# Pauses between x-row gathers in the head, and VectorE sums of four tiles ahead of one column-sum matmul

## The chip, the cores and the metric

The kernel runs on one core of one Trainium2 chip. A core has five engines with queues of their own: TensorE (PE, matmuls), VectorE (DVE), ScalarE (ACT), GpSimd (POOL) and SyncE (SP, which issues most DMAs). The metric is the device time of one execution in microseconds (us), lower is better.

## The reference, cut to what matters

```python
h = relu(layernorm(x))                        # 12500 nodes x 128
h = concat([h[src], bcol[src], edge_attr], 1) # 212500 edges, bcol = 0
m = h @ W1 + b1                               # 212500 x 256
h = relu(bn(m))                               # mean and variance over all edges, per column
ssum = segment_sum(h, dst)                    # dst is sorted
agg = ssum / max(cnt, 1)[:, None]
h2 = relu(bn(concat([h_nodes, bcol, agg], 1) @ W2 + b2))
return x + relu(h2 @ W3 + b3)
```

The batch norm of m needs the sums over all edges of each of the 256 columns of m and of its squares before any edge can go on.

## The kernel before

Nodes are tiled in 25 blocks of 512, edges in 416 groups of 512 (four tiles of 128 edges side by side in the free dimension, so that one group of m is 128 partitions x 1024 floats; the last group has 20 edges). There are three stages.

**Head.** For each node block, SP loads x, VectorE makes the layernorm statistics, ScalarE the rows h, TensorE transposes them (`turn(b)`, line 1262, counted by `s_hT`), ScalarE copies the transpose, and TensorE multiplies by the node part of W1 (`table(b)`, line 1270). VectorE adds the bias (line 875), and SP writes the block of the table P1 to DRAM. Meanwhile POOL gathers x rows for 20 of the edge groups (8, 28, 48, ...) with four indirect DMAs per group (line 590); these groups don't use the table but are multiplied in the edge stage. Then POOL writes the constant `pick` (lines 601 and 604) and waits until the whole table is written.

**Edge stage.** POOL gathers the rows of the table for the four tiles of a group straight into one of seven m slots (line 615). TensorE multiplies the group's edge attributes (line 1344) into one of three PSUM buffers, VectorE adds the two (line 1045; line 1041 for the 20 groups), SP writes m to DRAM (`m_d`), ScalarE squares m into one of three q slots (line 703), and TensorE sums the columns of m and of its squares over the 128 partitions with a stationary of ones, 32 columns wide (`stats`, lines 1287 to 1290): four matmuls over 512 columns, each in its own quarter of the array, that add up in one PSUM bank over all groups. TensorE runs `stats` three groups behind the edge attributes. POOL overwrites an m slot when the group seven earlier is written to DRAM (`s_mw`) and summed (`s_st`). Every fourth group from 106 on, VectorE and TensorE also count edges per node (`count_rows`, `count_slots`, lines 997 to 1010 and 1303 to 1310). All engine queues are written out in program order; engines meet through counting semaphores only.

**Second pass.** m is read back from DRAM, clipped, and summed per node by matmuls with 0/1 matrices; the node network follows.

Of the kernel before, what the change touches and what calls it, by code (L numbers as in the profile page):

```python
# [15 lines left out]
M_SLOTS = 7  # L16
Q_SLOTS = 3
M2_SLOTS = 6
# [7 lines left out]
X_GROUPS = 20  # L26
X_FIRST = 8
LEAD = 3
COUNT_SETS = 2
# [6 lines left out]
def build(nc, x, src_main, src_tail, dst_main, dst_tail, dst, ea_main, ea_tail, W1, b1, g1, be1, W2, b2, g2, be2, W3, b3, out):  # L36
# [89 lines left out]
    with ExitStack() as ctx:  # L126
# [23 lines left out]

        taken = [1024 * (M_SLOTS + Q_SLOTS + EA_SLOTS)]

# [7 lines left out]
        q_s = [flat[:, 1024 * (M_SLOTS + i):1024 * (M_SLOTS + i + 1)] for i in range(Q_SLOTS)]  # L160
        ea_s = [flat[:, 1024 * (M_SLOTS + Q_SLOTS + i):1024 * (M_SLOTS + Q_SLOTS + i + 1)] for i in range(EA_SLOTS)]
        assert M_SLOTS >= ROW_SLOTS + 2 and ROW_SLOTS * BN_ <= 2048
        p1_s = [m_s[i].rearrange("p (t f) -> p t f", t=4) for i in range(ROW_SLOTS)]
# [55 lines left out]

        totals = mid[:, 0:L]  # L220
        diag = mid[:, 2 * L:3 * L].rearrange("p (h f) -> p h f", h=2)
# [82 lines left out]
        t_col = sb("t_col", [P, 2])  # L304
        pick = sb("pick", [P, 2])
        g1_col, be1_col = sb("g1_col", [P, 2]), sb("be1_col", [P, 2])
# [53 lines left out]
        s_near, s_slots, s_cntmax = sem("s_near"), sem("s_slots"), sem("s_cntmax")  # L360
        s_cnt = sem("s_cnt")
        s_st = sem("s_st")
        s_pick, s_half, s_tot, s_fin = sem("s_pick"), sem("s_half"), sem("s_tot"), sem("s_fin")
        s_eat = sem("s_eat")
# [202 lines left out]
        def _(pool):  # L567
# [19 lines left out]
            pool.wait_ge(s_idx, 16)  # L587
            for j, g in enumerate(xg_at):
                for k in range(GT):
                    pool.indirect_dma_start(  # L590
                        out=xg[j][:, k, :], out_offset=None, in_=x,
                        in_offset=bass.IndirectOffsetOnAxis(ap=idx[:, GT * g + k:GT * g + k + 1].bitcast(U32), axis=0),
                    ).then_inc(s_xg, 16)
# [6 lines left out]
            pool.wait_ge(s_slotno, GT)  # L600
            pool.memset(pick[:, :], 0.0).then_inc(s_pick, 1)
            pool.wait_ge(s_pick, 1)
            for i in range(4):
                pool.memset(pick[32 * i:32 * i + 1, i // 2:i // 2 + 1], 1.0 / E).then_inc(s_pick, 1)
            pool.wait_ge(s_ei, 48)
            table_written(pool)
            for g in range(NG):
                if g in xg_no:
                    continue
                s, r = g % M_SLOTS, rows(g)  # L610
                if g >= M_SLOTS:
                    pool.wait_ge(s_mw[s], 16 * (g // M_SLOTS))
                    pool.wait_ge(s_st, g - M_SLOTS + 1)
                for k in range(tiles(g)):
                    pool.indirect_dma_start(  # L615
                        out=m_s[s][0:r, k * L:(k + 1) * L], out_offset=None, in_=P1_d,
                        in_offset=bass.IndirectOffsetOnAxis(ap=idx[0:r, GT * g + k:GT * g + k + 1].bitcast(U32), axis=0),
                    ).then_inc(s_gat[s], 16)
# [8 lines left out]
            flag = pool.alloc_register("wide_pool")  # L627
            pool.wait_ge(s_pick, 5)
            pool.wait_ge(s_m, NG)
# [23 lines left out]
        def _(act):  # L653
# [44 lines left out]
            for g in range(NG):  # L698
                r, w = rows(g), tiles(g) * L
                act.wait_ge(s_m, g + 1)  # L700
                if g >= Q_SLOTS:
                    act.wait_ge(s_st, g - Q_SLOTS + 1)
                act.activation(q_s[g % Q_SLOTS][0:r, 0:w], m_s[g % M_SLOTS][0:r, 0:w], ACT.Square).then_inc(s_q, 1)  # L703
# [116 lines left out]
        def _(dve):  # L820
# [209 lines left out]
            def gathered_before(g):  # L1030

                return 16 * sum(tiles(i) for i in range(g % M_SLOTS, g + 1, M_SLOTS) if i not in xg_no)

            for g in range(NG):
                s, r, w = g % M_SLOTS, rows(g), tiles(g) * L
                dve.wait_ge(s_eam, g + 1)
                if g in xg_no:
                    if g >= M_SLOTS:
                        dve.wait_ge(s_mw[s], 16 * (g // M_SLOTS))
                        dve.wait_ge(s_st, g - M_SLOTS + 1)  # L1040
                    dve.tensor_tensor(m_s[s].rearrange("p (t f) -> p t f", f=L), ps_m[place_m[g]].rearrange("p (t f) -> p t f", f=L),
                                      b1_bc.unsqueeze(1).to_broadcast([P, GT, L]), ALU.add).then_inc(s_m, 1)
                else:
                    dve.wait_ge(s_gat[s], gathered_before(g))
                    dve.tensor_tensor(m_s[s][0:r, 0:w], ps_m[place_m[g]][0:r, 0:w], m_s[s][0:r, 0:w], ALU.add).then_inc(s_m, 1)  # L1045
                if g in ranges:
                    ranges[g]()
# [4 lines left out]
                if g + 7 in xg_no:  # L1052
                    gathered_scale(xg_no[g + 7])
            def use_counts(time):
                dve.tensor_scalar(cnt_s[:, 1, :], ps_cnt[0:NH, 0:P], 1.0, None, ALU.max).then_inc(s_cntmax, 1)
# [7 lines left out]
            dve.wait_ge(s_st, NG)  # L1063
            dve.tensor_copy(totals, ps_tot[:, 0:L]).then_inc(s_half, 1)
            dve.wait_ge(s_half, 1)
            dve.tensor_tensor(totals, totals, ps_tot[:, L:], ALU.add).then_inc(s_tot, 1)
            flag = dve.alloc_register("wide_dve")
# [185 lines left out]
        def _(pe):  # L1253
# [27 lines left out]
            def stats(g):  # L1281

                pe.wait_ge(s_q, g + 1)
                r, m, q = rows(g), m_s[g % M_SLOTS], q_s[g % Q_SLOTS]
                last = GF - 1
                if g < GF:
                    pe.matmul(ps_tot[0:32, :], ones[:, 0:32], m[:, 0:2 * L], start=(g == 0), stop=False, skip_group_check=True)  # L1287
                    pe.matmul(ps_tot[32:64, :], ones[:, 0:32], m[:, 2 * L:], start=(g == 0), stop=(g == last), skip_group_check=True)  # L1288
                    pe.matmul(ps_tot[64:96, :], ones[:, 0:32], q[:, 0:2 * L], start=(g == 0), stop=False, skip_group_check=True)  # L1289
                    ins = pe.matmul(ps_tot[96:128, :], ones[:, 0:32], q[:, 2 * L:], start=(g == 0), stop=(g == last), skip_group_check=True)  # L1290
                else:
                    pe.matmul(ps_tot[0:32, 0:L], ones[0:r, 0:32], m[0:r, 0:L], start=False, stop=True, skip_group_check=True)
                    ins = pe.matmul(ps_tot[64:96, 0:L], ones[0:r, 0:32], q[0:r, 0:L], start=False, stop=True, skip_group_check=True)
                ins.then_inc(s_st, 1)

# [34 lines left out]
            for g in range(NG):  # L1330
# [31 lines left out]
            stats(NG - 3)  # L1362
            stats(NG - 2)
            stats(NG - 1)
            pe.wait_ge(s_tot, 1)
            pe.wait_ge(s_pick, 5)
# [211 lines left out]
```

## Time and profile before

| | us |
|---|---|
| median of three runs (range) | 3232.75 (3218.81 to 3233.07) |
| profiled execution, time | 3233.77 |
| profiled execution, span from first to last instruction | 3231.9 |
| PE busy in the span | 2463.5 (76%) |
| POOL busy | 1768.8 (55%) |
| DVE busy | 1392.6 (43%) |
| ACT busy | 970.3 (30%) |

A row of the profile gives a source line, an engine, an operation with output and inputs, how many there were, their busy time and mean duration, and then the idle time of the engine just before them with what ended it. "issue" is time in which the engine waited for nothing that the profile shows; "remote" is a wait that was ended by a semaphore whose sender had already finished some time before. PE is the matmul itself, PEld the load of its weights. A float32 matmul appears as two matmul records.

### The profile page before, as it was taken

To read this page: it belongs to the slowest core of one execution; us is meant where nothing else is said; L and a number is where in the kernel's file an instruction comes from. 1 tells how busy PE (TensorE), PEld (TensorE's weight loads), DVE (VectorE), ACT (ScalarE), POOL (GpSimd) and SP (SyncE) were. 2 spreads that over 40 slices of the span, in tenths; PEclk is the share of its full clock that TensorE was granted. 3 is DMA by queue.
4 is the path that set the end of the run, shared out by engine and by line. 5 is a ranking of instruction groups with operands and counts; after the bars stand their busy time and mean duration, and the time that the engine had idled before them with its cause. 6 is when DMAs were issued, how large, how long until landed. Compare 5 with 4: busy or idle time off the path is not lost. (4 is left out here: it accounts for less than half of the span.)

```text
span 3231.9 us, 34294 instructions
## 1 busy us (share of the span) xinstructions
PE 2463.5 (76%) x12138; PEld 914.4 (28%) x12138; DVE 1392.6 (43%) x2298; ACT 970.3 (30%) x1601; POOL 1768.8 (55%) x1850
## 2 busy tenths in 40 slices
PE   1467766774877677777786787778767999999998
PEld 1331222121222222222222222222212433444448
DVE  2432222233333332333232332323323889988878
ACT  1332212221222221222122121212212655655546
POOL 7246666665666666666666666666665222222220
PEclk6788887787888788888787888888877999999999
DMA  6356665664756666666666666666655899999965
GB/s 181 123 187 211 211 219 194 218 235 159 249 195 231 199 215 218 216 209 220 216 201 211 219 211 214 214 211 216 214 195 193 304 346 349 344 345 341 344 234 160
DMA packets 270622, 740.85 MB, mean 229 GB/s; under 512 B 46391, under 2 KB 98661, under 8 KB 270448
## 3 DMA queue, kind: packets, MB, share of 16 engines
q1 hardware_dynamic: 189152, 525.28, 45.5%
q0 software_dynamic: 78432, 212.46, 21.5%
q8 instruction: 99, 1.62, 0.2%
q10 hardware_dynamic: 2864, 0.86, 0.1%
q14 instruction: 75, 0.61, 0.1%
HBM read 501.63 MB, written 236.81 MB: 228 GB/s over the span
## 5 line engine op out<-in xcount | busy, mean ns | idle before, releaser
L615 POOL DMA_INDIRECT sums<-P_d,late x1581 | 1517.7, 960 | 849.2 <-issue 455.2
L1045 DVE TENSOR_TENSOR sums<-psum,sums 128x1024 f32<-128x1024 f32 x396 | 480.1, 1220 | 1514.4 <-remote 884.8
L1344 PE MATMUL psum<-late,sums 128*128 128x512 f32 x1660 | 947.1, 685 | 225.8 <-issue 162.9
L703 ACT ACTIVATE sums<-sums 128x1024 f32<-128x1024 f32 x416 | 437.9, 1054 | 1730.6 <-remote 1042.9
L1287 PE MATMUL psum<-sums,ones 128*32 128x512 f32 x830 | 488.9, 668 | 95.5 <-issue 62.8
L1344 PEld LDWEIGHTS psum<-late,sums 128*128 128x128 f32 x1660 | 314.4, 209 | 853.8 <-issue 740.4
L1290 PE MATMUL psum<-sums,ones 128*32 128x512 f32 x830 | 499.0, 679 | 53.3 <-issue 52.5
L1289 PE MATMUL psum<-sums,ones 128*32 128x512 f32 x830 | 494.6, 675 | 40.8 <-issue 39.9
L1288 PE MATMUL psum<-sums,ones 128*32 128x512 f32 x830 | 491.1, 671 | 34.1 <-issue 32.8
L1088 DVE TENSOR_TENSOR late<-late,psum 128x1024 f32<-128x1024 f32 (+1 forms) x407 | 481.6, 1211 | 35.5 <-DMA late<-m_d 34.0
L644 POOL TENSOR_TENSOR late<-dst_f,iota 128x384 f32<-128x384 f32 (+1 forms) x139 | 115.1, 829 | 379.7 <-PE psum L1456 375.9
L1456 PE MATMUL psum<-late 128*32 128x256 f32 x3250 | 253.8, 390 | 25.1 <-DVE late L1088 23.7
L1287 PEld LDWEIGHTS psum<-sums,ones 128*32 128x32 f32 x830 | 62.1, 112 | 400.2 <-issue 310.4
L1437 PE MATMUL psum<-sums,W2s 128*128 128x512 f32 (+1 forms) x300 | 164.1, 631 | 0.0
L1303 PE MATMUL psum<-late 128*98 128x128 f32 x278 | 54.1, 322 | 128.7 <-DVE late L1010 79.6
L1456 PEld LDWEIGHTS psum<-late 128*32 128x32 f32 x3250 | 67.6, 108 | 215.2 <-DVE late L1088 161.4
L624 POOL TENSOR_TENSOR sums<-sums,mid 128x1024 f32<-128x1024 f32 (+1 forms) x25 | 58.2, 2326 | 112.6 <-ACT mid L739 105.3
L792 ACT ACTIVATE mid<-psum 128x256 f32<-128x256 f32 x139 | 53.4, 384 | 204.9 <-PE psum L1456 204.8
L1467 PE MATMUL psum<-late,mid 128*128 128x128 f32 x556 | 99.2, 301 | 0.0
L1270 PE MATMUL psum<-late,nodes 128*128 128x256 f32 x196 | 58.0, 448 | 54.0 <-ACT nodes L683 28.3
L1290 PEld LDWEIGHTS psum<-sums,ones 128*32 128x32 f32 x830 | 63.5, 113 | 110.8 <-issue 110.7
L1303 PEld LDWEIGHTS psum<-late 128*98 128x98 f32 x278 | 42.9, 193 | 172.2 <-DVE late L1010 97.7
(206 smaller groups left out, 2046.5 us busy)
## 6 DMA issues: line engine op xcount, KB each, us to landing
m_d<-sums SPq DMA_DIRECT2D x415, 512.0 KB
late<-m_d SPq DMA_DIRECT2D x406, 512.0 KB, 5.4
sums<-in_ea_main SPq DMA_DIRECT2D x103, 512.0 KB
sums<-P_d,late POOLq DMA_INDIRECT x1581
P_d<-sums SPq DMA_DIRECT2D x24, 512.0 KB, 2.9
nodes<-in_x SPq DMA_DIRECT2D x24, 256.0 KB
late<-in_x SPq DMA_DIRECT2D x24, 256.0 KB, 3.1
out<-late SPq DMA_DIRECT2D x24, 256.0 KB, 2.4
```

The costliest lines, as they stand in the source:

```text
L615: pool.indirect_dma_start(out=m_s[s][0:r, k * L:(k + 1) * L], out_offset=None, in_=P1_d, in_offset=bass.IndirectOffsetOnAxis(ap=idx[0:r, G ...
L644: pool.tensor_tensor(sel[:, s % SEL_SLOTS, 0:n, :], dst_f[:, s * SG * GT:s * SG * GT + n].unsqueeze(2).to_broadcast([P, n, SPAN]), iota[:, ...
L703: act.activation(q_s[g % Q_SLOTS][0:r, 0:w], m_s[g % M_SLOTS][0:r, 0:w], ACT.Square).then_inc(s_q, 1)
L1045: dve.tensor_tensor(m_s[s][0:r, 0:w], ps_m[place_m[g]][0:r, 0:w], m_s[s][0:r, 0:w], ALU.add).then_inc(s_m, 1)
L1088: return dve.tensor_tensor(v, v, ps_T[0:r, :].unsqueeze(1).to_broadcast([r, nt, L]), ALU.max)
L1287: pe.matmul(ps_tot[0:32, :], ones[:, 0:32], m[:, 0:2 * L], start=(g == 0), stop=False, skip_group_check=True)
L1288: pe.matmul(ps_tot[32:64, :], ones[:, 0:32], m[:, 2 * L:], start=(g == 0), stop=(g == last), skip_group_check=True)
L1289: pe.matmul(ps_tot[64:96, :], ones[:, 0:32], q[:, 0:2 * L], start=(g == 0), stop=False, skip_group_check=True)
L1290: ins = pe.matmul(ps_tot[96:128, :], ones[:, 0:32], q[:, 2 * L:], start=(g == 0), stop=(g == last), skip_group_check=True)
L1344: ins = pe.matmul(ps_m[place_m[g]][:, 2 * i * L:2 * (i + 1) * L], ea[:, i * P:(i + 1) * P], W1c[:, :], start=True, stop=g not in xg_no, sk ...
L1437: ins = pe.matmul(ps_n[unit % 2][:, 0:n], W2s[:, k, c * P:(c + 1) * P], v[:, c0:c0 + n], start=(k == 0), stop=(k == 2))
L1456: ins = pe.matmul(ps_slot[s % 2][j * SPAN:(j + 1) * SPAN, :], sel[0:r, s % SEL_SLOTS, i * GT + k, :], m2_of(g)[0:r, k * L:(k + 1) * L], st ...
```

## The change

In the head POOL now waits for transposed node blocks before some of its x-row groups. In the edge stage VectorE gets two reduces per group, one group behind its add: the four tiles of m are added into 256 columns, and the four tiles of the squares into another 256. TensorE's four column-sum matmuls per group become one over these 512 columns, four groups behind the edge attributes. The slots of m and q are now released by VectorE's reduces (`s_sum`) and no more by TensorE's sums (`s_st`). There are two q slots and three buffers of sums. At the end, totals are one copy of one partition and four matmuls against a 1x1 `pick`.

```diff
-Q_SLOTS = 3
+Q_SLOTS = 2
+TILE_SUMS = 3
+SUMS_BEHIND = 4
+X_BEHIND = {5: 3, 9: 7, 13: 13, 17: 20}
...
+        tile_sums = [flat[:, taken[0] - 2 * GE:taken[0] - GE], flat[:, taken[0] - GE:taken[0]], mid[:, 0:2 * L]]
-        totals = mid[:, 0:L]
+        totals = mid[0:1, 0:2 * L]
...
             for j, g in enumerate(xg_at):
+                if j in X_BEHIND:
+                    pool.wait_ge(s_hT, min(X_BEHIND[j], NB))
                 for k in range(GT):
                     pool.indirect_dma_start(
...
-            pool.memset(pick[:, :], 0.0).then_inc(s_pick, 1)
-            pool.wait_ge(s_pick, 1)
-            for i in range(4):
-                pool.memset(pick[32 * i:32 * i + 1, i // 2:i // 2 + 1], 1.0 / E).then_inc(s_pick, 1)
+            pool.memset(pick[:, :], 1.0 / E).then_inc(s_pick, 1)
...
                     pool.wait_ge(s_mw[s], 16 * (g // M_SLOTS))
-                    pool.wait_ge(s_st, g - M_SLOTS + 1)
+                    pool.wait_ge(s_sum, 2 * (g - M_SLOTS + 1))
...
                 if g >= Q_SLOTS:
-                    act.wait_ge(s_st, g - Q_SLOTS + 1)
+                    act.wait_ge(s_sum, 2 * (g - Q_SLOTS + 1))
...
+            def sum_tiles(g):
+
+                r, w, o = rows(g), tiles(g) * L, tile_sums[g % TILE_SUMS]
+                if g >= TILE_SUMS:
+                    dve.wait_ge(s_st, g - TILE_SUMS + 1)
+                dve.wait_ge(s_m, g + 1)
+                dve.tensor_reduce(o[0:r, 0:L], m_s[g % M_SLOTS][0:r, 0:w].rearrange("p (t f) -> p f t", f=L),
+                                  AX.X, ALU.add).then_inc(s_sum, 1)
+                dve.wait_ge(s_q, g + 1)
+                dve.tensor_reduce(o[0:r, L:], q_s[g % Q_SLOTS][0:r, 0:w].rearrange("p (t f) -> p f t", f=L),
+                                  AX.X, ALU.add).then_inc(s_sum, 1)
+
...
+                if g:
+                    sum_tiles(g - 1)
                 if g in ranges:
                     ranges[g]()
...
+            sum_tiles(NG - 1)
...
-            dve.tensor_copy(totals, ps_tot[:, 0:L]).then_inc(s_half, 1)
-            dve.wait_ge(s_half, 1)
-            dve.tensor_tensor(totals, totals, ps_tot[:, L:], ALU.add).then_inc(s_tot, 1)
+            dve.tensor_copy(totals, ps_tot[0:1, :]).then_inc(s_tot, 1)
...
-                pe.wait_ge(s_q, g + 1)
...
-                    pe.matmul(ps_tot[0:32, :], ones[:, 0:32], m[:, 0:2 * L], start=(g == 0), stop=False, skip_group_check=True)
-                    pe.matmul(ps_tot[32:64, :], ones[:, 0:32], m[:, 2 * L:], start=(g == 0), stop=(g == last), skip_group_check=True)
-                    pe.matmul(ps_tot[64:96, :], ones[:, 0:32], q[:, 0:2 * L], start=(g == 0), stop=False, skip_group_check=True)
-                    ins = pe.matmul(ps_tot[96:128, :], ones[:, 0:32], q[:, 2 * L:], start=(g == 0), stop=(g == last), skip_group_check=True)
...
+                pe.wait_ge(s_sum, 2 * (g + 1))
+                r = rows(g)
+                pe.matmul(ps_tot[0:32, :], ones[0:r, 0:32], tile_sums[g % TILE_SUMS][0:r, :], start=(g == 0), stop=(g == GF),
+                          skip_group_check=True).then_inc(s_st, 1)
...
-                if g >= 3:
-                    stats(g - 3)
+                if g >= SUMS_BEHIND:
+                    stats(g - SUMS_BEHIND)
...
             for h in range(2):
-                ins = pe.matmul(ps_fin[:, h, :], totals[:, h * P:(h + 1) * P], pick[:, :], start=True, stop=True)
+                for v in range(2):
+                    ins = pe.matmul(ps_fin[:, h, v:v + 1], totals[:, v * L + h * P:v * L + (h + 1) * P], pick[:, :],
+                                    start=True, stop=True)
```

## Rows read from the trace of the kernel before

**Rows 1.** Busy us by stage: window, its length, engines' busy (instructions), clock, DMA, GB/s.

```profile
40.00:110.00 70.00, 9.50 (x24) 6.65 (x24) 7.88 (x37) 4.67 (x11) 50.61 (x61) 0.52 0.30 92
...
187.00:2465.00 2278.00, 1669.06 (x5844) 510.25 (x5846) 672.81 (x1189) 477.82 (x531) 1507.77 (x1571) 0.82 0.63 211
2465.00:3232.00 767.00, 719.77 (x5997) 347.36 (x5990) 648.73 (x820) 437.21 (x933) 182.20 (x175) 0.98 0.85 301
```

**Rows 2.** Costliest groups: the table gathers; busy, mean ns, then idle before.

```profile
L615 POOL DMA_INDIRECT sums<-P_d,late x1581 | 1517.7, 960 | 849.2 <-issue 455.2
```

**Rows 3.** POOL's waits, 187 to 2465 us: total us, times, longest.

```profile
POOL sums L615 <- remote: 253.8, 90, 5.9
POOL sums L615 <- DMA P_d<-sums: 76.2, 1, 76.2
POOL sums L615 <- PE psum L1290: 63.5, 44, 15.4
```

**Rows 4.** POOL's timeline at a stop: start, duration, in brackets idle before.

```profile
1459.31 0.95 POOL L615 DMA_INDIRECT sums<-P_d,late  x1 [0.30 <-issue]
1463.16 0.94 POOL L615 DMA_INDIRECT sums<-P_d,late  x1 [2.91 <-PE psum L1290]
```

**Rows 5.** TensorE's timeline, column sums of one group, then edge attributes.

```profile
1434.60 0.62 PE L1287 MATMUL psum<-sums,ones 128*32 128x512 f32 x1
...
1435.05 0.59 PE L1287 MATMUL psum<-sums,ones 128*32 128x512 f32 x1
...
1435.60 1.99 PE L1344 MATMUL psum<-late,sums 128*128 128x512 f32 x4
```

**Rows 6.** TensorE's timeline in a slow stretch.

```profile
1538.04 1.01 PE L1287 MATMUL psum<-sums,ones 128*32 128x512 f32 x1 [0.17 <-issue]
...
1545.04 1.01 PE L1288 MATMUL psum<-sums,ones 128*32 128x512 f32 x1 [1.79 <-issue]
...
1549.23 1.01 PE L1289 MATMUL psum<-sums,ones 128*32 128x512 f32 x1 [1.08 <-issue]
```

**Rows 7.** VectorE's waits, 187 to 2465 us.

```profile
DVE sums L1045 <- remote: 884.8, 126, 19.4
```

**Rows 8.** POOL's timeline in the head: first and last of the 80 x-row gathers.

```profile
5.76 1.17 POOL L590 DMA_INDIRECT sums<-in_x,late  x1 [2.81 <-DMA late<-in_src_main]
...
104.60 0.94 POOL L590 DMA_INDIRECT spare<-in_x,late  x1 [0.30 <-issue]
```

**Rows 9.** VectorE's timeline in the head.

```profile
71.13 1.29 DVE L875 TENSOR_TENSOR sums<-psum,late 128x512 f32<-128x512 f32 x2 [25.26 <-remote]
```

**Rows 10.** TensorE's timeline in the head: transposes of blocks 2, 4, 6, 11 and 24.

```profile
31.70 1.11 PE L1262 MATMUL psum<-ident,sums 128*128 128x128 f32 x4 [7.53 <-issue]
...
74.47 0.90 PE L1262 MATMUL psum<-ident,sums 128*128 128x128 f32 x3 [15.60 <-issue]
...
121.46 1.12 PE L1262 MATMUL psum<-ident,sums 128*128 128x128 f32 x4 [1.80 <-ACT sums L676]
...
141.26 0.60 PE L1262 MATMUL psum<-ident,sums 128*128 128x128 f32 x4
...
179.09 0.40 PE L1262 MATMUL psum<-ident,sums 128*128 128x128 f32 x2 [0.40 <-ACT sums L676]
```

**Rows 11.** VectorE's groups by form: reduces, strided operands, contiguous operands; mean ns.

```profile
L899 DVE TENSOR_REDUCE rng<-sums 128x5 f32<-128x1920 f32 x1 | 2.1, 2144 | 0.0
L971 DVE SCALAR_TENSOR_TENSOR off_n<-sums,slot_no 32x139 f32<-32x139 f32 x4 | 1.8, 456 | 0.1
L973 DVE TENSOR_SCALAR late<-sums,slot_no 32x139 f32<-32x139 f32 x4 | 1.3, 328 | 0.0
L967 DVE TENSOR_REDUCE sums<-sums 128x139 f32<-128x556 f32 x1 | 0.7, 709 | 0.0
L856 DVE SCALAR_TENSOR_TENSOR late<-sums,bcol,late 128x256 f32<-128x256 f32 x1 | 0.5, 484 | 0.0
L1081 DVE TENSOR_SCALAR mid<-ident,t_col 128x128 f32<-128x128 f32 x2 | 0.5, 282 | 0.0
```

More of the change, by code:

```diff
@@ L149, in n1_rows @@
             return sums[:, 0, c0 - BN_:c0 - BN_ + n] if b else spare[:, 0:n]
-        taken = [1024 * (M_SLOTS + Q_SLOTS + EA_SLOTS)]
+        taken = [1024 * (M_SLOTS + Q_SLOTS + EA_SLOTS) + 2 * GE]
         def early(cols, parts=P):
@@ L161, in build @@
         ea_s = [flat[:, 1024 * (M_SLOTS + Q_SLOTS + i):1024 * (M_SLOTS + Q_SLOTS + i + 1)] for i in range(EA_SLOTS)]
+        tile_sums = [flat[:, taken[0] - 2 * GE:taken[0] - GE], flat[:, taken[0] - GE:taken[0]], mid[:, 0:2 * L]]
+        assert len(tile_sums) == TILE_SUMS and 2 * L == GE
         assert M_SLOTS >= ROW_SLOTS + 2 and ROW_SLOTS * BN_ <= 2048
@@ L304, in build @@
         t_col = sb("t_col", [P, 2])
-        pick = sb("pick", [P, 2])
+        pick = sb("pick", [1, 1])
         g1_col, be1_col = sb("g1_col", [P, 2]), sb("be1_col", [P, 2])
@@ L361, in build @@
         s_cnt = sem("s_cnt")
+        s_sum = sem("s_sum")
         s_st = sem("s_st")
-        s_pick, s_half, s_tot, s_fin = sem("s_pick"), sem("s_half"), sem("s_tot"), sem("s_fin")
+        s_pick, s_tot, s_fin = sem("s_pick"), sem("s_tot"), sem("s_fin")
         s_eat = sem("s_eat")
@@ L627, in _ @@
             flag = pool.alloc_register("wide_pool")
-            pool.wait_ge(s_pick, 5)
+            pool.wait_ge(s_pick, 1)
             pool.wait_ge(s_m, NG)
@@ L1039, in _ @@
                         dve.wait_ge(s_mw[s], 16 * (g // M_SLOTS))
-                        dve.wait_ge(s_st, g - M_SLOTS + 1)
+                        dve.wait_ge(s_sum, 2 * (g - M_SLOTS + 1))
                     dve.tensor_tensor(m_s[s].rearrange("p (t f) -> p t f", f=L), ps_m[place_m[g]].rearrange("p (t f) -> p t f", f=L),
@@ L1281, in stats @@
             def stats(g):
-                pe.wait_ge(s_q, g + 1)
-                r, m, q = rows(g), m_s[g % M_SLOTS], q_s[g % Q_SLOTS]
-                last = GF - 1
-                if g < GF:
-                    pe.matmul(ps_tot[0:32, :], ones[:, 0:32], m[:, 0:2 * L], start=(g == 0), stop=False, skip_group_check=True)
-                    pe.matmul(ps_tot[32:64, :], ones[:, 0:32], m[:, 2 * L:], start=(g == 0), stop=(g == last), skip_group_check=True)
-                    pe.matmul(ps_tot[64:96, :], ones[:, 0:32], q[:, 0:2 * L], start=(g == 0), stop=False, skip_group_check=True)
-                    ins = pe.matmul(ps_tot[96:128, :], ones[:, 0:32], q[:, 2 * L:], start=(g == 0), stop=(g == last), skip_group_check=True)
[L1291 to L1294, printed above, removed]
+                pe.wait_ge(s_sum, 2 * (g + 1))
+                r = rows(g)
+                pe.matmul(ps_tot[0:32, :], ones[0:r, 0:32], tile_sums[g % TILE_SUMS][0:r, :], start=(g == 0), stop=(g == GF),
+                          skip_group_check=True).then_inc(s_st, 1)
             def sets_of(q):
@@ L1361, in _ @@
                     pe.transpose(psum[0:2 * GC, 7, 0:P], rng[:, :], ident[:, :]).then_inc(s_rngT, 1)
-            stats(NG - 3)
-            stats(NG - 2)
-            stats(NG - 1)
+            for g in range(NG - SUMS_BEHIND, NG):
+                stats(g)
             pe.wait_ge(s_tot, 1)
-            pe.wait_ge(s_pick, 5)
+            pe.wait_ge(s_pick, 1)
             pe.wait_ge(s_m, NG)
             for h in range(2):
-                ins = pe.matmul(ps_fin[:, h, :], totals[:, h * P:(h + 1) * P], pick[:, :], start=True, stop=True)
+                for v in range(2):
+                    ins = pe.matmul(ps_fin[:, h, v:v + 1], totals[:, v * L + h * P:v * L + (h + 1) * P], pick[:, :],
+                                    start=True, stop=True)
             ins.then_inc(s_fin, 1)
```

## The prediction

> **What bounds the kernel now.** First the busy time by stage [rows 1]. Three stages follow each other: a head up to 187 us, in which the table P1 of multiplied node rows is made; the edge stage, 187 to 2465 us, 2278 us for 416 groups or 5.48 us each; and the second pass, 767 us. In the second pass TensorE is busy for 720 of 767 us and its code is not edited, so I cost it at nothing. In the edge stage no engine is full: TensorE 1669, POOL 1508, VectorE 673 of 2278 us. So something waits, and the next views say who.
>
> POOL's group of table gathers [rows 2] has 1581 instructions with 1517.7 us busy and 455.2 us of "issue" between them: (1517.7 + 455.2) / 1581 = 1.248 us per gather, 1973 us in all. That is the floor of the edge stage as long as POOL issues these gathers, 4.74 us per group over 416. The stage is 2278 - 1973 = 305 us longer, and the list of POOL's waits in that stage [rows 3] has about that: 253.8 + 63.5 us in 134 stops, put down to "remote" and to TensorE's column sums of line 1290 (the 76.2 us are the wait for the table in the head). A gather of group g waits for two things, the write of m of group g-7 to DRAM and the column sums of group g-7. In POOL's timeline [rows 4] a run of gathers 1.25 us apart breaks off, and the next comes 2.91 us late, released by line 1290. So what the edge stage loses, it loses mostly to late news of TensorE's column sums.
>
> Why is a TensorE that has 27% of idle time late? Where it runs well [rows 5], the column sums take 1434.60 to 1435.60, 1.00 us, and the whole group about 3. But TensorE has stretches [rows 6] in which its instructions come one at a time, 1.08 to 1.79 us of "issue" apart: six passes of lines 1287 to 1289 that run side by side elsewhere take 11 us there (1538.04, the first, to 1549.23). The granted clock is 0.82 over the stage [rows 1]. VectorE has the same trouble by another road: of its idle time before the add, 884.8 us are "remote", once 19.4 us long [rows 7].
>
> In the head the same shows more strongly while POOL gathers x rows without a break, from 5.76 to 105.5 us [rows 8]: between 40 and 110 us TensorE is busy for 9.50 of 70 us, VectorE for 7.88 [rows 1], and VectorE's addition for table block 1 waits 25.26 us [rows 9]. Once the gathers are over, transposes of node blocks (line 1262) follow at (179.09 - 141.26) / 13 = 2.91 us per block, thirteen of them [rows 10].
>
> **The change, part by part.** *Column sums.* TensorE's four column-tiled matmuls become one over 512 columns. Beside each other, the four take 1.00 us; one after another, two passes of one of them would take about that too (the 1.00 consists of a first pass of all four, 0.45, and a second, 0.55). I cost TensorE's busy elapsed time at no change. What falls is the number of instructions: 5844 matmul records in the stage are 14 per group [rows 1], 8 of them column sums; after the change 2 of 8 remain, so 8 per group, 57%. If the slow stretches come by the number of instructions that TensorE has to be given, they and POOL's stops fall by 43%: 305 x 0.43 = 131 us. Bounds: nothing, if they come by time, and 305 us, if the floor is reached. POOL's release and ScalarE's move from TensorE's semaphore to VectorE's.
>
> *VectorE's two reduces.* Each takes 128x1024 to 128x256. Contiguous reduces took 709 ns for 556 elements and 2144 for 1920 [rows 11]: 1.052 ns per element and 124 ns fixed, so 1.20 us for 1024. But here neighbouring reads are 1 KB apart, and no reduce in the trace reads so. Two instructions do read every fourth float. Line 973, one input, took 328 ns for 139; the like contiguous line 1081 took 282 for 128, so 294 for 139; the extra is 34 ns, 0.24 per element, which makes 1.45 us for 1024. Line 971, two inputs of which one is strided, took 456; line 856 by 484 for 256 gives 361 for 139; the extra is 95 ns, 0.68 per element, or 1.90 us. If every element took twice as long, it would be 2.28 us. The reduce has one input, so I take 1.45 and keep 1.20 and 2.28 as ends. The Trainium skill ("Advanced Engine Details and Errata", section "SBUF Cachelines") says that SBUF is read at full rate only where two accesses fall on one line of 16 bytes; every read of these reduces leaves the line, and lines 971 and 973 agree that this costs something, 973 that it is not a doubling. By that rule the slow rival below gets its weight.
>
> VectorE has 673 / 416 = 1.62 us of work per group now. With two reduces it has 4.02 (at 1.20), 4.52 (at 1.45), 5.42 (at 1.90) or 6.18 us (at 2.28), against POOL's 4.74. So at the value I take, the reduces lie hidden behind the gathers, with 0.2 us per group to spare; that cover is gone at 1.56 us per reduce. Behind the reduces of group g-1 stands the counting of slots, and the add of g+1; the reduces wait for the squares of g-1, which ScalarE makes during the add of g. But a VectorE that has been kept waiting for TensorE (19.4 us once) makes up little per group. Therefore I don't give the change the whole 131 us, but two thirds: **-90 us in the edge stage**. ScalarE with two q buffers instead of three waits for the reduce of two groups ago, which is released before its own input is there: nothing. The shorter tail (one copy, four tiny matmuls, four memsets fewer on an idle POOL) is some 2 us at most and lost in the rest.
>
> *Waits in the head.* POOL stops before gathers of x group 5, 9, 13 and 17 until blocks 3, 7, 13 and 20 are transposed. Queued behind it are only gathers that are used in the edge stage, and POOL waits 76.2 us for the table anyway [rows 3]: that hides the pauses. The sum is: 5.8 us start, 80 x 1.248 = 100 us of gathers, the blocks that aren't transposed during a burst at 2.91 each, a recovery per pause, and 8 us from the last transpose (179) to the first table gather (187). Burst one passes three blocks by 31.70 now. Afterwards only one block or so in 20 us: the fifth comes at 74.47 [rows 10]. If each later burst of 16 passes two blocks and each of five recoveries costs 3 us (the stop of 2.91 us in rows 4): 106 + (22 - 8) x 2.91 + 15 + 8 = 170, so -17. Three blocks and 2.5 us give 156 (-31). The worst is the recovery as it is now, from 105.5 to the transpose at 121.46, 16 us, in each of the five with 0.8 blocks: 106 + 55 + 80 + 8 = 249 (+62). I take **-20 us**.
>
> Sum: 3233.8 us of the profiled run (span 3231.9) - 90 - 20 = 3124. The median, 3232.75, lies 1 us lower: **3123 us**.
>
> **Rivals.** *VectorE becomes the bound* (slower). It decides from 1.56 us per reduce. At 1.90, 416 x 5.42 = 2255 us, plus waits of 0.3 us a group (125) that nothing makes up: 2380, +102 - 20, so 3315. At 2.28, 416 x 6.18 = 2571 plus nothing to 125: +293 to +418, 3500 to 3630. For it: line 971 and the stride of 1 KB. Against it: line 973, whose operand count is that of the reduce.
>
> *The late semaphore stays, at another place.* VectorE's add waits for TensorE's multiplication of the group's edge attributes, whose news comes late too [rows 7], and the reduces stand behind the add. POOL then stops for VectorE in place of TensorE, as long and as often; the edge stage gains 0 to 30, and with the head -31 to +30 the time is 3170 to 3262. For it: the 884.8 us. Against: POOL is up to six groups, some 28 us, ahead of the add, more than the longest lateness.
>
> *POOL reaches its floor.* All 305 us go but 20 to 60: 3233 - 265 - 20, so 2930 to 2990. Against it: with no stops, the stretches in which TensorE crawls have nothing that ends them, as in the head.
>
> **How the numbers follow.** Forecast (3020 to 3190 us) 0.45; VectorE bound at about 1.9 us per reduce 0.15, at about 2.3 us 0.13; lateness moved 0.18; POOL's floor 0.09. A measurement of this kernel tells about 0.5% from no change, 16 us. Faster: 0.45 + 0.09 + 0.05 of the lateness case = 0.59. Same: 0.09 of it and 0.01 of the 1.9 us case = 0.10. Slower: 0.04 + 0.14 + 0.13 = 0.31. The range 2970 to 3330 leaves out the 2.3 us case and part of the floor case, 0.18; the likeliest case's own range is 3020 to 3190.
>
> **What would show it.** The reduces' mean time says at once which case holds: under 1.56 us or over. If I am right, POOL's waits in the edge stage fall from 317 to about 220 us and name VectorE; TensorE's slow stretches come about half as often; the first table gather starts between 156 and 185 us; the second pass stays at 767 us. I am wrong if VectorE is over nine tenths busy from 187 us on with POOL stopping every group, if POOL's stops stay as they were with VectorE idle on "remote", or if each pause in the head is followed by a crawl of 10 us and more.

## The result and the profile after

The changed kernel takes 3345.26 us (median of ten runs, 3328.19 to 3360.53) where the one before takes 3232.24: 1.0348 of its time, 95% interval 1.0321 to 1.0376. The forecast was 3123 us, faster, with a range up to 3330; it was wrong. It came nearest to the rival "VectorE becomes the bound", which stood at 3315 us with a chance of 0.15.

First the table gathers, which mark the stages: one row per kernel, with min, median and max of the duration in ns and the starts of the first and the last.

```profile
L620 POOL DMA_INDIRECT sums<-P_d,late x1581: 911/946/2038, 148.8 to 2543.6; - x198
```

Before, they ran from 187.4 to 2477.1 us. So the profiled execution (span 3326.2, before 3231.9) is made of: a head 38.6 us shorter; 2394.8 us from the first gather to the last in place of 2289.7, 105.1 longer; and 782.6 us after the last gather in place of 754.8, 27.8 longer, most of it the groups that VectorE still has to add and sum when POOL is through. -38.6 + 105.1 + 27.8 = +94.3 (the profiled execution, 3327.97 us, is one of the shorter ones of its kernel; the medians are 113 us apart). The end of the sums is marked by the copy of the totals, first before, then after: 7.4 us behind the last gather, then 33.2.

```profile
L1064 DVE COPY mid<-psum x1: 425/425/425, 2484.5 to 2484.5; 128x256 f32<-128x256 f32 x1
```

```profile
2576.77 0.68 DVE L1085 COPY mid<-psum 1x512 f32<-1x512 f32 x1 [1.81 <-PE psum L1304]
```

The head is right in kind. POOL's stops ahead of x-row gathers are these (start, duration, in brackets the stop):

```profile
34.75 0.94 POOL L598 DMA_INDIRECT sums<-in_x,late  x1 [3.76 <-remote]
...
57.94 0.94 POOL L598 DMA_INDIRECT sums<-in_x,late  x1 [3.52 <-remote]
...
87.30 0.94 POOL L598 DMA_INDIRECT sums<-in_x,late  x1 [7.65 <-PE psum L1281]
...
119.19 0.94 POOL L598 DMA_INDIRECT sums<-in_x,late  x1 [12.22 <-PE psum L1281]
```

27 us of stops, hidden in what was a wait of 76.2 us for the table [rows 3] and is one of 14.0 now. Between 40 and 110 us TensorE is busy for 37.55 us where it was for 9.50 [rows 1]:

```profile
40.00:110.00 70.00, 37.55 (x158) 29.48 (x156) 35.75 (x143) 27.86 (x71) 43.30 (x44) 0.80 0.55 175
...
187.00:2465.00 2278.00, 1481.16 (x3285) 481.76 (x3283) 2049.52 (x1941) 458.72 (x505) 1420.05 (x1496) 0.81 0.61 202
```

The second row is the stretch of time that was the edge stage before: VectorE, third pair, is busy for 2049.52 of 2278 us, before for 672.81. Its groups by form, over the whole execution, say what with (busy us, mean ns, idle before; 138 more of each line write to the third buffer, at 1916 and 1884 ns):

```profile
L1045 DVE TENSOR_REDUCE sums<-sums 128x256 f32<-128x1024 f32 x277 | 530.5, 1915 | 89.9 <-remote 74.3 <-issue 8.4 <-PE psum L1304 7.2
L1048 DVE TENSOR_REDUCE sums<-sums 128x256 f32<-128x1024 f32 x277 | 521.9, 1884 | 0.0
```

A reduce takes 1.90 us, not the 1.45 of the forecast. And POOL's waits in that stage now name VectorE's second reduce:

```profile
POOL sums L620 <- DVE sums L1048: 223.3, 63, 17.7
POOL sums L620 <- DVE mid L1048: 120.8, 34, 10.5
```

344 us in 97 stops where "remote" and TensorE's sums made 317 in 134 [rows 3]. That is not yet the 105 us. Over the whole execution the "issue" time ahead of the table gathers grows by 84 us, from 455.2 [rows 2] to 538.9:

```profile
POOL sums L620 <- issue: 538.9, 1480, 2.8
```

An ordinary gap between two gathers is 0.30 us. Between 300 and 2300 us POOL has 84 gaps of over 0.6 us that are put down to "issue", 105 us in all, where the kernel before has 8, with 12 us. Of these 84, 67 end 0.74 to 0.76 us after a reduce of line 1048, as all 60 gaps of that size do that are put down to this line. So most of them are stops for VectorE too. The 105 us are then 38 of named stops (355 in all, before 318) and 84 of "issue", less 16 of shorter gathers. Of whatever name, POOL's gaps over 0.6 us are 144 in these 2000 us, 405 us together; before they were 78, with 280.

For TensorE the "issue" time ahead of its column sums falls from 62.8 + 39.9 + 32.8 + 52.5 = 188 us in the four lines to 43.5 + 19.4 = 63 us in the one. There are 784 of these records in place of 3268, though, so it is no less per record. Beside that, TensorE now waits longer for VectorE's counting, the result of which lines 1303 (before) and 1314 (after) multiply; these are the rows after and then before:

```profile
L1304 PE MATMUL psum<-sums,ones 128*32 128x512 f32 x524 | 324.9, 707 | 116.9 <-DVE sums L1048 73.3 <-issue 43.5
L1304 PE MATMUL psum<-mid,ones 128*32 128x512 f32 x260 | 163.7, 717 | 63.5 <-DVE mid L1048 43.8 <-issue 19.4
L1314 PE MATMUL psum<-late 128*98 128x128 f32 x278 | 78.1, 432 | 469.4 <-issue 270.4 <-DVE late L1015 199.0
```

```profile
L1303 PE MATMUL psum<-late 128*98 128x128 f32 x278 | 54.1, 322 | 128.7 <-DVE late L1010 79.6 <-issue 49.0
```

All 41 of the gaps over 0.6 us ahead of line 1314 that are put down to "issue" between 300 and 2300 us end 0.05 or 0.06 us behind VectorE's line 1015.

### The profile page after: what moved, and what is told of

It is laid out like the page before. It is cut to its first block, busy times and chain, and to the rows that moved or that the text cites. A ratio compares the mean times of both kernels' runs of the same rounds, so it can differ in the third digit from the quotient of the medians.

```text
span 3326.2 us, 30559 instructions
## 1 busy us (share of the span) xinstructions
PE 2352.1 (71%) x9650; PEld 908.5 (27%) x9650; DVE 2881.1 (87%) x3129; ACT 975.1 (29%) x1601; POOL 1754.3 (53%) x1846
## 4 chain that ended last, share of the span: by engine, by line
DVE 38%; PE 31%; issue 20%; another core or an unknown queue 7%; DMA 4%; ACT 1%; DVEq 0%; SPq 0%; POOL 0%; POOLq 0%
DVE sums L1048 11%; DVE sums L1062 9%; PE psum L1355 7%; PE psum L1449 6%; PE psum L1468 6%; DVE mid L1048 6%; DVE sums L1045 5%; PE psum L1304 4%; DMA late<-m_d 3%; DVE mid L1045 2%; PE psum L1548 2%; PE psum L1479 2%; PE psum L1407 1%; PE psum L1314 1%
## 5 line engine op out<-in xcount | busy, mean ns | idle before, releaser
L620 POOL DMA_INDIRECT sums<-P_d,late x1581 | 1501.5, 950 | 908.2 <-issue 538.9
L1045 DVE TENSOR_REDUCE sums<-sums 128x256 f32<-128x1024 f32 x278 | 530.9, 1910 | 89.9 <-remote 74.3
L1355 PEld LDWEIGHTS psum<-late,sums 128*128 128x128 f32 x1660 | 326.9, 219 | 797.8 <-issue 664.9
L1048 DVE TENSOR_REDUCE sums<-sums 128x256 f32<-128x1024 f32 x278 | 522.3, 1879 | 0.0
L1304 PE MATMUL psum<-sums,ones 128*32 128x512 f32 x556 | 346.8, 711 | 146.8 <-DVE sums L1048 91.4
L1314 PE MATMUL psum<-late 128*98 128x128 f32 x278 | 78.1, 432 | 469.4 <-issue 270.4
L1045 DVE TENSOR_REDUCE mid<-sums 128x256 f32<-128x1024 f32 x138 | 264.4, 1916 | 58.8 <-remote 48.2
L1048 DVE TENSOR_REDUCE mid<-sums 128x256 f32<-128x1024 f32 x138 | 260.0, 1884 | 0.0
L1304 PE MATMUL psum<-mid,ones 128*32 128x512 f32 x276 | 174.3, 719 | 76.5 <-DVE mid L1048 53.5
L1314 PEld LDWEIGHTS psum<-late 128*98 128x98 f32 x278 | 55.0, 264 | 525.2 <-issue 304.9
L1304 PEld LDWEIGHTS psum<-sums,ones 128*32 128x32 f32 x556 | 41.0, 115 | 348.7 <-issue 195.0
L598 POOL DMA_INDIRECT sums<-in_x,late x76 | 74.0, 974 | 51.9 <-issue 21.6
```

Of the source, the lines that this page charges most:

```text
L620: pool.indirect_dma_start(out=m_s[s][0:r, k * L:(k + 1) * L], out_offset=None, in_=P1_d, in_offset=bass.IndirectOffsetOnAxis(ap=idx[0:r, G ...
L1045: dve.tensor_reduce(o[0:r, 0:L], m_s[g % M_SLOTS][0:r, 0:w].rearrange("p (t f) -> p f t", f=L), AX.X, ALU.add).then_inc(s_sum, 1)
L1048: dve.tensor_reduce(o[0:r, L:], q_s[g % Q_SLOTS][0:r, 0:w].rearrange("p (t f) -> p f t", f=L), AX.X, ALU.add).then_inc(s_sum, 1)
L1304: pe.matmul(ps_tot[0:32, :], ones[0:r, 0:32], tile_sums[g % TILE_SUMS][0:r, :], start=(g == 0), stop=(g == GF), skip_group_check=True).the ...
L1314: ins = pe.matmul(ps_cnt[0:NH, 0:P], slot_row[:, i, 0:NH], slot_col[:, i, :], start=(s == 0), stop=(s == NS - 1), skip_group_check=True)
L1355: ins = pe.matmul(ps_m[place_m[g]][:, 2 * i * L:2 * (i + 1) * L], ea[:, i * P:(i + 1) * P], W1c[:, :], start=True, stop=g not in xg_no, sk ...
```

## The experiments

All ratios are to the kernel before, run on the same chip. "The kernel before with the pauses" serves as the base without the reduces.

### The two halves apart

```diff
-X_BEHIND = {5: 3, 9: 7, 13: 13, 17: 20}
+X_BEHIND = {}
```

> The changed kernel without the pauses in the head. Theory: the pauses and the reduces don't touch each other; the first table gather goes back from 148.8 to about 187 us, the edge stage stays 2428 us long, so 3345 + 38 = 3383 us. Rival: what the head gains is lost again in the edge stage, because VectorE sets its end in any case; then about 3345 us.

3375.1 us, 1.0462 (1.0422 to 1.0501).

```diff
+X_BEHIND = {5: 3, 9: 7, 13: 13, 17: 20}
             for j, g in enumerate(xg_at):
+                if j in X_BEHIND:
+                    pool.wait_ge(s_hT, min(X_BEHIND[j], NB))
```

> The kernel before with the pauses in the head alone. Theory: the first table gather comes at about 149 instead of 187 us and the rest is as it was, 3232 - 38 = 3194 us. Rival: the head is shorter, but the edge stage loses as much, about 3232 us.

3189.06 us beside 3226.99 for the kernel before on that chip, 0.9869 (0.9833 to 0.9904), with the first table gather at 145.7 us. So the pauses are worth 30 to 38 us on either kernel and are not given back later. All of the loss belongs to the other half of the change, the reduces and what came with them: 3345 - 3189 = 156 us.

### What a reduce costs, and what the edge stage makes of a cheaper one

```diff
-                dve.tensor_reduce(o[0:r, 0:L], m_s[g % M_SLOTS][0:r, 0:w].rearrange("p (t f) -> p f t", f=L),
+                dve.tensor_reduce(o[0:r, 0:L], m_s[g % M_SLOTS][0:r, 0:w].rearrange("p (f t) -> p f t", f=L),
```

(the same in the reduce of the squares; the sums are then of other columns)

> The changed kernel with each reduce over four neighbouring floats in place of four floats 1 KB apart: as many elements in and out, but the sums are of other columns. Theory (the distance of the reads costs the time): the reduces take 1.20 us instead of 1.90, VectorE has about 4.0 us of work per group, POOL stops much less, and the time falls below 3232 us; to about 3100 if POOL's stops fall to half, about 2960 if POOL reaches its floor. Rival (a reduce of four costs its 1.90 us however it reads, for its 256 results): 1.90 us and 3345 us. Second rival: 1.20 us, but VectorE now waits for TensorE's late semaphores, and the time is 3200 us and more.

The reduces fall to 1.21 us, so the distance of the reads costs 0.69 us each. But the time is 3276.34 us, 1.0161 (1.0108 to 1.0215). The second rival has it: of the 156 us, 69 are the distance of the reads, and 87 remain with reduces that leave VectorE a third of its time. The groups of VectorE between 300 and 2300 us show what it does there:

```profile
L1062 DVE TENSOR_TENSOR sums<-psum,sums 128x1024 f32<-128x1024 f32 x334 | 405.7, 1215 | 175.8 <-remote 131.2 <-issue 29.6 <-PE psum L1355 14.7
L1045 DVE TENSOR_REDUCE sums<-sums 128x256 f32<-128x1024 f32 x235 | 284.2, 1209 | 292.6 <-remote 258.9 <-PE psum L1304 25.7 <-issue 8.1
```

It waits, "remote", for semaphores whose senders are done. One stop of POOL in that kernel, in order of time:

```profile
1556.54 1.04 PE L1304 MATMUL psum<-mid,ones 128*32 128x512 f32 x2
...
1558.66 0.94 POOL L620 DMA_INDIRECT sums<-P_d,late  x1 [0.30 <-issue]
1562.80 1.22 DVE L1045 TENSOR_REDUCE sums<-sums 128x256 f32<-128x1024 f32 x1 [10.24 <-remote]
...
1563.94 1.21 DVE L1048 TENSOR_REDUCE sums<-sums 128x256 f32<-128x1024 f32 x1
...
1565.89 0.95 POOL L620 DMA_INDIRECT sums<-P_d,late  x1 [6.29 <-DVE sums L1048]
```

TensorE's last matmul ends at 1557.6 us; POOL runs out of free slots at 1559.6; VectorE, idle for 10.24 us, gets going at 1562.8; then two reduces stand ahead of the release, and POOL goes on at 1565.9. Before, the late news released POOL directly, in rows 4 after 2.91 us; here it releases VectorE, and POOL waits for the reduces as well. That is one stop. On average, between 300 and 2300 us, POOL's gaps over 0.6 us grow less than that: 69 of 4.6 us, 318 us together, where the kernel before with the pauses has 74 of 3.8, 278 us.

Then the distance alone, another one from group to group, with a line of its own for each (the first case of the reduce of m; the others alike):

```diff
+                n = (1, 2, 4, 8, 32, 256)[g % 6] if g < GF else 256
+                if n == 1:
+                    ins = dve.tensor_reduce(o[0:r, 0:L].rearrange("p (a f) -> p a f", f=1),
+                                            m.rearrange("p (a t f) -> p a f t", f=1, t=tiles(g)), AX.X, ALU.add)
```

> The changed kernel with another distance between the four floats of one sum from group to group, 1, 2, 4, 8, 32 and 256 floats in turn, in both reduces: the sums are of other columns in all but the last. Theory: what costs is that neighbouring reads fall on different lines of 16 bytes; 1.21 us at a distance of 1, a little more at 2, the full 1.9 us from 4 on, however far. Rival: the time grows with the distance, and 4 costs about the 1.45 us that line 973 of the kernel before gave.

These are the reduces of the squares for 1, 2, 4, 32 and 256 floats, and of m for 8:

```profile
L1057 DVE TENSOR_REDUCE sums<-sums 128x256 f32<-128x1024 f32 x58 | 113.7, 1961 | 46.3 <-remote 39.0 <-PE psum L1340 7.4
...
L1074 DVE TENSOR_REDUCE mid<-sums 128x256 f32<-128x1024 f32 x57 | 111.3, 1952 | 0.0
...
L1080 DVE TENSOR_REDUCE sums<-sums 128x256 f32<-128x1024 f32 x58 | 110.0, 1897 | 0.0
L1083 DVE TENSOR_REDUCE mid<-sums 128x256 f32<-128x1024 f32 x58 | 109.5, 1888 | 0.0
...
L1068 DVE TENSOR_REDUCE sums<-sums 128x256 f32<-128x1024 f32 x58 | 70.2, 1210 | 0.0
...
L1071 DVE TENSOR_REDUCE sums<-sums 128x256 f32<-128x1024 f32 x57 | 69.0, 1210 | 0.0
```

Line 1068 is distance 1 and 1071 distance 2: 1.21 us. Line 1074 is 4, 1057 is 8, 1080 is 32, 1083 is 256: 1.89 to 1.96 us. It is a step between 8 and 16 bytes and no slope. That is the rule of the Trainium skill that the prediction cites ("Advanced Engine Details and Errata", section "SBUF Cachelines": two accesses must fall on a line of 16 bytes). The Trainium skill's page "SBUF — State Buffer" (section "Door 1: The DMA port swizzle") counts four float32 as still free; here a distance of four already pays in full. The single run of this kernel took 3326.0 us, beside the shortest of the changed kernel's ten, 3328.19: no gain can be read from it, although a third of the reduces are cheap.

> The changed kernel with the same sums made by four contiguous additions (two of 128x512, two of 128x256) in place of two reduces. Theory: 0.68 + 0.68 + 0.43 + 0.43 = 2.2 us in place of 3.8, VectorE has 3.9 us per group and is no longer the bound; the time comes near that of the contiguous reduces, below 3232 us. Rival: additions with two SBUF inputs lengthen POOL's gathers, from 0.95 us to 1.1 us and more on average; then the edge stage is longer by 1581 x 0.15 = 240 us and the time is 3300 us or more.

```diff
+                    dve.tensor_tensor(q[:, 0:h], q[:, 0:h], q[:, h:], ALU.add).then_inc(s_fold, 1)
+                    dve.wait_ge(s_fold, 2 * g + 1)
+                    dve.tensor_tensor(q[:, h:], m[:, 0:h], m[:, h:], ALU.add).then_inc(s_fold, 1)
+                    dve.tensor_tensor(o[:, L:], q[:, 0:L], q[:, L:h], ALU.add).then_inc(s_sum, 1)
+                    dve.wait_ge(s_fold, 2 * g + 2)
+                    dve.tensor_tensor(o[:, 0:L], q[:, h:h + L], q[:, h + L:], ALU.add).then_inc(s_sum, 1)
```

3239.93 us, 1.0033 (1.0011 to 1.0055): the same sums for 105 us less, but still 51 us over the base without them. Neither forecast came (below 3232 us, 3300 us or more), but both mechanisms show. POOL's group between 300 and 2300 us, and then that of the kernel before with the pauses:

```profile
L621 POOL DMA_INDIRECT sums<-P_d,late x1355 | 1416.3, 1045 | 584.7 <-issue 400.5 <-DVE sums L1055 103.1 <-DVE mid L1055 72.9
```

```profile
L618 POOL DMA_INDIRECT sums<-P_d,late x1375 | 1326.5, 965 | 674.8 <-issue 395.7 <-remote 227.1 <-PE psum L1293 52.0
```

POOL's named stops fall to 176 + 8 us, from 279, but a gather takes 1045 ns, where it takes 965 with the pauses alone: 80 ns x 1581 = 126 us. With contiguous reduces it takes 972 ns. So this VectorE work with two SBUF inputs lengthens the gathers, and the reduces hardly do.

### Room between the engines

Four buffers of sums in place of three, in the changed kernel, in that with contiguous reduces and in that with additions:

```diff
-TILE_SUMS = 3
+TILE_SUMS = 4
-        tile_sums = [flat[:, taken[0] - 2 * GE:taken[0] - GE], flat[:, taken[0] - GE:taken[0]], mid[:, 0:2 * L]]
+        tile_sums = [flat[:, taken[0] - 2 * GE:taken[0] - GE], flat[:, taken[0] - GE:taken[0]], mid[:, 0:2 * L], mid[:, 2 * L:4 * L]]
```

> The changed kernel with four buffers of sums in place of three, so that a reduce waits for TensorE's sums of the group four back, not three. Theory A (VectorE's own work is the bound, 5.3 us per group busy, and its waits are behind the bound): 3345 us, within 20. Theory B (the three buffers tie VectorE to TensorE's late semaphore, and each wait comes on top of VectorE's work): the 0.5 us per group of idle time falls by half or more, and the time by 100 us and more, to 3245 or less.

> The kernel with reduces over neighbouring floats (sums of other columns) and four buffers of sums. Theory B: VectorE's waits before the first reduce (440 us in 2000) go, POOL stops less, and the time falls from 3276 to 3150 us or less, below the kernel before with pauses (3189). Rival: the late semaphore that holds VectorE is also that of the edge attributes; the waits move from the reduce to the add, the 6.3 us stops of POOL stay, and the time is 3276 us within 25.

> The kernel with four contiguous additions and four buffers of sums. Theory B: POOL's stops (199 us) fall by half, 3240 - 100 = 3140 us. Rival: the longer gathers (1.04 us on average) set the time and the stops move to the add, 3240 us within 25.

3362.71 us, 1.0423 (1.0346 to 1.0499); 3293.5 us, 1.0198 (1.0149 to 1.0247); 3249.43 us, 1.0066 (1.0038 to 1.0093). No gain in any; theory B falls. With contiguous reduces the wait has only moved from the reduce to the add behind it (waits of VectorE, 300 to 2300 us):

```profile
DVE sums L1062 <- remote: 563.8, 55, 20.2
DVE sums L1062 <- issue: 56.1, 10, 13.3
```

Next, still with four buffers, m reduced straight after its add (the edit is cut to its core), so that POOL's slot comes free one group earlier and without the squares' reduce ahead of it:

```diff
-                    pool.wait_ge(s_sum, 2 * (g - M_SLOTS + 1))
+                    pool.wait_ge(s_sum, g - M_SLOTS + 1)
+                    pool.wait_ge(s_q, g - M_SLOTS + 1)
...
+                sum_m(g)
                 if g:
-                    sum_tiles(g - 1)
+                    sum_q(g - 1)
```

> The changed kernel with four buffers of sums, in which VectorE reduces m of group g straight after its add (POOL's slot waits for this reduce and for the square alone), and the squares of g-1 after that. POOL's room ahead of VectorE's wait for TensorE grows by one group. Theory (each stop of POOL is a late semaphore of the edge attributes and then VectorE's queue up to the release): fewer and shorter stops, 429 us of them fall by 100 us or more, to 3260 us or less. Rival (VectorE's work alone sets the time): as with four buffers alone, 3363 us within 20.

> The same order of work with reduces over neighbouring floats (sums of other columns). Theory: from 3294 us with four buffers down by 80 us or more, to 3210 us or less, since a stop no longer holds two reduces ahead of the release. Rival: POOL stops as long as before, because no news comes until it stops, and the time stays at 3294 us within 25.

3399.31 us, 1.0480 (1.0458 to 1.0503), and 3320.22 us, 1.0251 (1.0222 to 1.0280): no faster than with four buffers alone (0.5% slower, both, with intervals that overlap). My theory of that point falls too. POOL's waits with contiguous reduces show what took the place:

```profile
POOL sums L622 <- DMA m_d<-sums: 203.3, 52, 16.8
POOL sums L622 <- DVE mid L1047: 31.1, 10, 7.6
```

Now it is the news of the write of m to DRAM that comes last. In the kernel before with the pauses, one group more of room, then one less:

```diff
-M_SLOTS = 7
-Q_SLOTS = 3
+M_SLOTS = 8
+Q_SLOTS = 2
```

> The kernel before with the pauses, eight m slots and two q slots in place of seven and three. Theory: POOL gets further ahead before it has to stop for TensorE's late semaphore, six or seven groups between stops in place of five or six; 291 us of stops fall by 40 us, 3189 - 40 = 3150 us. Rival: ScalarE waits for TensorE with two q slots, and gives the gain back, 3189 us or more.

```diff
-M_SLOTS = 7
+M_SLOTS = 6
```

> The kernel before with the pauses and six m slots in place of seven: one group less of room ahead. Theory (room ahead is not what POOL lacks; it stops after a time, and only its stopping brings the news): 3189 us within 16. Rival (each group of room saves POOL stops): stops come closer together, one group of 28 us sooner, 291 us of stops grow by 50 us and more, 3240 us or more.

3210.94 us, 0.9906 (0.9879 to 0.9934), and 3186.75 us, 0.9860 (0.9812 to 0.9908). More room gains nothing (two q slots came with it and may cost what there is); less room costs nothing.

### Where the late news comes from

From group 16 on, POOL gathers only two of the four tiles of a group; the other half of the table's contribution to m is left out.

```diff
-                for k in range(tiles(g)):
+                for k in range(gathers(g)):
...
+    def gathers(g):
+        return min(tiles(g), 4 if g < 16 else 2)
```

> The changed kernel in which POOL gathers only the first two tiles of a group from group 16 on (the other two tiles of m keep old values: that part of the table is left out). Theory (late semaphores come with POOL's steady issue of gathers): POOL has pauses in every group, semaphores come in time, VectorE is the only bound and works without waiting: 2 x 1.90 + 1.22 + 0.4 less the overlap of neighbours gives 5.2 us per group, an edge stage of about 2165 us in place of 2428, and 3345 - 263 = 3080 us. Rival (TensorE and VectorE wait for each other in any case): VectorE stays one tenth idle, 5.8 us per group, 3345 us within 40.

> The kernel before with the pauses, gathering two tiles of four in the same way. Theory: without reduces nothing holds VectorE, TensorE's 3 to 3.5 us per group is the pace, an edge stage of 1250 to 1450 us, and 2150 to 2350 us in all. Rival: TensorE is as late as before, and the stage shortens only with the gathers' own time where POOL is the bound: 5.5 us per group, 3189 us within 100.

3102.37 us, 0.9601 (0.9542 to 0.9660), for the changed kernel, and 2243.31 us, 0.6942 (0.6890 to 0.6985), for the kernel before with the pauses. The windows 300 to 1300 us of the two, the first with reduces:

```profile
300.00:1300.00 1000.00, 685.44 (x1527) 219.97 (x1527) 993.64 (x941) 222.30 (x244) 352.63 (x364) 0.86 0.53 177
```

```profile
300.00:1300.00 1000.00, 988.82 (x4576) 341.00 (x4575) 535.04 (x992) 368.55 (x411) 603.58 (x597) 0.99 0.83 291
```

With the reduces, VectorE is busy for 993.64 of 1000 us: nothing else is left, so 3102 us is about what the reduces allow. That is less than the kernel before takes: of the changed kernel's 3345 us, by this estimate, 243 come on top of VectorE's own work. Without them TensorE is busy for 988.82 at a granted clock of 0.99, and VectorE's "remote" waits before the add, 689.4 of 2000 us in the kernel before with the pauses, are 5.3 of these 1000 (that kernel first):

```profile
DVE sums L1048 <- remote: 689.4, 87, 18.4
```

```profile
DVE sums L1051 <- PE psum L1350: 237.8, 129, 3.9
...
DVE sums L1051 <- remote: 5.3, 2, 3.3
```

More bytes move than in the edge stage before (291 GB/s against 211 [rows 1]), and POOL itself is busy for 604 of 1000 us against 1508 of 2278. Nor are POOL's gathers much rarer in time: 597 in these 1000 us, where the kernel before with the pauses has 683. And TensorE has all its instructions per group, 4576 matmul records in 1000 us where that kernel has 2504; its list of waits holds two in this window, 8.4 and 2.8 us, both for VectorE, and no "issue". So neither a high DMA load nor the number of TensorE's instructions suffices to make the news late, and hardly the mere share of time that POOL is busy. What differs is that POOL has half the gathers per group and stops in two groups of three (215 gaps over 0.6 us, 1.3 us on average, for 315 groups), where the kernel with the pauses and all gathers stops in one of five. Does it help to make it stop more often with all its gathers?

```diff
-                    pool.wait_ge(s_st, g - M_SLOTS + 1)
+                    pool.wait_ge(s_st, g - 4 + 1)
```

> The kernel before with the pauses, in which a gather of group g waits for TensorE's column sums of group g-4 in place of g-7: POOL must stop more often. Theory (news comes when POOL stops, and a short stop in nearly every group is enough): shorter stops, about 1.3 us each as with half the gathers, in most groups; 0.7 us per group is what the stops cost now, so 3189 us within 60, with VectorE's 'remote' waits mostly gone. Rival (what is late is late by itself): every lateness now stops POOL, three groups sooner, and the time rises by 150 us or more, to 3340 us and beyond.

> The same with a wait for group g-5. Theory: between the two, 3189 us within 40, possibly under it. Rival: 3270 us and more.

3253.1 us, 1.0026 (1.0013 to 1.0040), for g-4 and 3204.65 us, 0.9876 (0.9848 to 0.9903), for g-5. On that chip the kernel before took 3244.31 us, on the base's 3226.99, so by the ratios g-4 is 1.6% slower than the base, some 50 us, and g-5 the same. VectorE's waits with g-4, 300 to 2300 us, and then POOL's:

```profile
DVE sums L1048 <- DMA sums<-P_d,late: 1178.5, 280, 8.3
...
DVE sums L1048 <- remote: 3.7, 1, 3.7
```

```profile
POOL sums L618 <- PE psum L1293: 236.6, 111, 18.4
POOL sums L618 <- remote: 85.1, 28, 4.4
```

VectorE's 689 us of "remote" are gone, as good as all; it waits for gathers in their place. That does not show that TensorE's news comes sooner: with less room ahead the gathers land last, and a wait is put down to what came last. POOL's stops grow only from 279 to 322 us, and its gaps over 0.6 us from 74 to 89, 3.5 us on average. So the nearer group did not bring the frequent short stops that it was meant to bring, and whether such stops would help is not shown; nothing is gained.

## Why the prediction was wrong, point by point

Of the 222 us between 3123 and 3345, 90 are the gain of the edge stage that did not come, 87 what is lost even with contiguous reduces, and 69 what the distance of the reads adds; the pauses alone came out 24 below their part of the sum.

*The reduce's duration.* The first step that failed is the choice of 1.45 us, by line 973: "The reduce has one input, so I take 1.45". It is 1.90 us. The extra per element, (1.90 - 1.21) / 1024 = 0.67 ns, is within 0.01 of line 971's 0.68 [rows 11]. A count of inputs was no reason; the step between 2 and 4 floats shows that the distance decides. Why line 973 paid only 0.24 was not tried.

*VectorE's cover.* I had put the point from which VectorE is the bound at 1.56 us, and the rival beyond it at 5.42 us of work per group plus 0.3 of waits, 3315 us. With half the gathers VectorE is the bound (993.64 of 1000 us). In the changed kernel it is busy for 0.90 of the edge stage, just under the nine tenths that I had named as a sign, and POOL stops 144 times for 345 groups. Between 300 and 2300 us VectorE has 1815.28 us of work and 185 of idle time for these groups: 5.26 and 0.54 us each. So the rival had the place, and its sum came within 30 us partly by luck, as its work was too large and its waits too small. I gave it too little of a chance.

*The gain of 90 us.* The step that would have failed with cheap reduces too is "they and POOL's stops fall by 43%", if TensorE's slow stretches come by the number of its instructions. With contiguous reduces POOL's gaps over 0.6 us grow from 278 to 318 us, and its idle time per gather between 300 and 2300 us is 703.6 / 1334 = 0.53 us, where it is 674.8 / 1375 = 0.49 with the pauses alone; the time is 3276 us against 3189. TensorE's "issue" time did fall with its records, but the kernel before with half its gathers lists none of it, with all its records. So the number of instructions is not what brings the stretches, and the late news goes when POOL has fewer gathers per group and stops between them.

*The rival "The late semaphore stays, at another place"* is what the kernel with contiguous reduces shows: VectorE waits for TensorE, and POOL for VectorE. I had priced it at 0 to 30 us gained; it costs 87. In the profiled executions (3275.2 against 3194.3 us) it is 63 us more from the first gather to the last, in which the reduces stand between the late news and the release, and 18 us more behind it, as VectorE has more left to do. The two q slots in place of three came with the reduces; no run takes them apart, so what they cost is open.

*The head.* -20 us forecast, -38.6 measured; the later bursts pass four or five blocks each, where I had two, and three at best, with some 27 us of stops; that is beyond the better end of -31. The 16 us recovery of the worst case came only once nearly, in a stop of 12.22 us.

*The second pass and the tail* are unchanged but for the 27.8 us behind the last gather, which I had at nothing: I had counted only the copy and matmuls saved there.

What stays open is why semaphores come late while POOL gathers without a break. The runs show that they do, and that half the gathers per group end it; not by what means.

The fastest versions are the kernel before with the pauses alone, with seven or six m slots: 3189 and 3187 us, 1.3% and 1.4% under the kernel before.

## What to carry to other kernels

Before summing tiles with a strided reduce, price it with the distance of its innermost reads: from 16 bytes on, float32 reduces cost 1.6 times as much here. Ask of moved work not only whether the engine has time for it but whether it now stands between a late signal and the engine that sets the pace; work there lengthened POOL's stops, from 3.8 to 4.6 us on average, even on an engine with a third of its time free. And part a change with two ideas: one half was worth 1.3%, the other cost 5%.

## What the runs showed that I had not expected

Additions with two SBUF inputs on VectorE lengthen POOL's gathers from 965 to 1045 ns on average; reduces hardly do (950 ns in the changed kernel, 972 with contiguous reads). With half its gathers the kernel before moves 291 GB/s and its edge stage goes at TensorE's pace, with a mean granted clock of 0.99 where it was 0.82 [rows 1]. And POOL's stops in the kernel with the pauses alone come to 279 to 322 us of 2000, whether it may run ahead of the column sums by seven groups or by four.
